# A transformer layer with routed experts: one-operation root seed, the clamp of the key norms folded into a product, the second norm's offset on another engine

**Profile.** One profiled execution on the slowest core, in us unless ns is written; L12 is line 12 of the kernel. 1 busy time (PEld: TensorE's weight loads), 2 busy tenths in 40 slices (PEclk: granted clock), 3 DMA queues, 4 the chain that ended last, 5 costly groups with the idle time before them and its releaser, 6 DMA issues. The chain is left out here.

```text
span 439.3 us, 8655 instructions
## 1 busy us (share of the span) xinstructions
PE 387.1 (88%) x2288; PEld 297.2 (68%) x2288; DVE 334.5 (76%) x987; ACT 201.7 (46%) x505; POOL 287.1 (65%) x354
## 2 busy tenths in 40 slices
PE   7867796778999999999988878888998998999885
PEld 3453363366687786976757656776887887888475
DVE  6779998895899999999999876454665666566635
ACT  4453334453546466464532353424554555555630
POOL 0145653858488887887878868672786787588600
PEclk8999998875999999999999899899999999999999
DMA  9800020100010000000000011132333333232197
GB/s 249 297 1 0 0 75 24 30 18 1 1 35 14 21 24 8 31 20 14 32 6 26 25 32 42 32 92 56 98 93 84 86 87 97 67 92 74 42 361 208
DMA packets 27808, 28.50 MB, mean 65 GB/s; under 512 B 4458, under 2 KB 21746, under 8 KB 27618
## 3 DMA queue, kind: packets, MB, share of 16 engines
q1 hardware_dynamic: 23442, 19.07, 14.6%
q0 software_dynamic: 4320, 8.89, 6.2%
HBM read 16.97 MB, written 12.03 MB: 66 GB/s over the span
## 5 line engine op out<-in xcount | busy, mean ns | idle before, releaser
L1221 POOL TENSOR_TENSOR qS<-S,qT 128x512 f32<-128x512 f32 x56 | 74.5, 1332 | 13.0 <-DVE S L1513 12.6
L1370 POOL DMA_INDIRECT y_dram<-S x71 | 70.7, 996 | 18.2 <-issue 16.7
L1243 POOL DMA_INDIRECT h_dram<-h,target_i x56 | 56.1, 1002 | 15.4 <-issue 14.8
L1785 DVE COPY qS<-ff 128x256 f32<-128x256 f32 x71 | 30.2, 425 | 41.5 <-PE ff L868 41.0
L1500 DVE TENSOR_TENSOR at<-at,khat 128x512 f32<-128x512 f32 x64 | 43.9, 690 | 3.7 <-PE at L584 2.9
L1170 ACT ACTIVATE S<-ff 128x256 f32<-128x256 f32 x71 | 27.2, 384 | 34.4 <-PE ff L861 34.4
L1513 DVE TENSOR_TENSOR_SCAN S<-decay,S,at 128x512 f32<-128x512 f32 x32 | 40.7, 1273 | 0.6
L583 PE MATMUL at<-vT_hi,spread_v 128*128 128x512 f32 x64 | 32.1, 501 | 9.2 <-DVE S L1513 7.6
L1513 DVE TENSOR_TENSOR_SCAN S<-decay,at 128x512 f32<-128x512 f32 x32 | 38.7, 1213 | 0.6
L1035 ACT ACTIVATE work<-ff 128x512 f32<-128x512 f32 x32 | 19.0, 594 | 39.8 <-PE ff L507 39.0
L859 PE MATMUL ff<-w_hi,vT_lo 128*128 x71 | 34.2, 482 | 3.2 <-issue 3.2
(11 more groups left out here) (272 smaller groups left out, 1032.2 us busy)
## 6 DMA issues: line engine op xcount, KB each, us to landing
S<-h_dram SPq DMA_DIRECT2D x71, 64.5 KB, 1.8
xall<-in_x SPq DMA_DIRECT2D x8, 256.0 KB, 5.4
work<-in_w13T SPq DMA_DIRECT2D x8, 256.0 KB, 2.6
w_hi<-y_dram SPq DMA_DIRECT2D x8, 256.0 KB, 4.9
w_lo<-y_dram SPq DMA_DIRECT2D x8, 256.0 KB, 5.6
out<-xall SPq DMA_DIRECT2D x8, 256.0 KB, 2.9
w_sb<-in_w2T SPq DMA_DIRECT2D x1, 1280.0 KB, 7.0
y_dram<-S POOLq DMA_INDIRECT x71, 2.3
```

Of the source, the lines that this page charges most:

```text
L1221: pool.tensor_tensor(qS[:, v, :], S[:, v, :], qT[:, b % 2, :], ALU.mult).then_inc(s_qS, 1)
L1243: pool.indirect_dma_start(out=h_dram[:, :], out_offset=bass.IndirectOffsetOnAxis(ap=target_i[:, b % 2, k, t:t + 1], axis=0), in_=token_row ...
L1370: pool.indirect_dma_start(out=y_dram[:, :], out_offset=bass.IndirectOffsetOnAxis(ap=rows[:, u, P:P + 1].bitcast(I32), axis=0), in_=y_sb[:, ...
L1785: dve.tensor_copy(t_GT[:, u % RING, :], ff[2 + u % 2][:, 0:HID]).then_inc(s_tGT, 1)
```

**Starting point.**

| what | value |
|---|---|
| time, median of 3 | 445.89 us (444.08 to 448.23) |
| the profiled execution, own time / span | 441.1 us / 439.3 us |
| PE busy | 387.1 us (88%) |
| VectorE (DVE) busy | 334.5 us (76%) |
| GpSimd (POOL) busy | 287.1 us (65%) |
| ScalarE (ACT) busy | 201.7 us (46%) |
| one steady period, 171.19 to 199.08 us | 27.89 us: PE 27.30, DVE 26.51, POOL 23.14, ACT 15.35 us busy |
| the routed experts, 296 to 420 us | 124 us: PE 116.39, DVE 72.94, POOL 86.38 us busy |

**Reference program.**

```python
h = _layernorm(x) * (1 + ca) + sa                 # x: (4, 1024, 128)
q, k, v = (_silu(h @ W.T).reshape(b, n, H, HD) for W in (Wq, Wk, Wv))   # H = 16, HD = 8
f = jax.nn.log_sigmoid(h @ Wf.T)
k = k / jnp.maximum(jnp.linalg.norm(k, axis=-1, keepdims=True), EPS_NORM)   # EPS_NORM = 1e-12
# scan over the tokens: S = exp(f) * S + k v^T ; o = q S
o = o * sigmoid(h @ Wg1.T @ Wg2.T)
o = (o - mean(o)) / jnp.sqrt(var(o) + 1e-5) * ln_w
x = x + ga * (o @ Wo.T)
h = _layernorm(x) * (1 + cb) + sb                 # the second norm
# two shared experts and the best 2 of 8 routed ones, each silu(h @ w1.T) * (h @ w3.T) @ w2.T
x = x + gb * (shared + sum of the two weighted routed experts)
```

**Change tried.** The seed of the reciprocal root was two VectorE operations on integers, a shift and a multiply-add; it is now one multiply-add of the bits by -0.5, so each root has 9 dependent operations and not 10. The clamp of the squared key norms by 1e-24 ahead of the root is gone; the product of the keys with the widened roots takes the minimum with 1e12 in the same operation. The offset `nmr2` of the second norm, one VectorE operation after the roots, is now two GpSimd operations: the mean times -1, and that times the root. They are put at fixed places of GpSimd's queue.

```diff
 def rsqrt(dve, link, y, x, t, s):
-    link(dve.tensor_scalar(t.bitcast(I32), x.bitcast(I32), 1, None, ALU.logical_shift_right))
-    link(dve.tensor_scalar(y.bitcast(I32), t.bitcast(I32), -1, RSQRT_SEED, ALU.mult, ALU.add))
+    link(dve.tensor_scalar(y.bitcast(I32), x.bitcast(I32), -0.5, float(RSQRT_SEED), ALU.mult, ALU.add))
     link(dve.tensor_tensor(t, x, y, ALU.mult))
...
-RSQRT_STEPS = 10
+RSQRT_STEPS = 9
...
+            def negate_mean(b):
+                wait(pool, s_st, 2 * b + 2)
+                wait(pool, s_st2, b)
+                pool.tensor_tensor(nmean2[:, :], mv2[:, :, 0], minus[:, :], ALU.mult).then_inc(s_nmean2, 1)
+
+            def offset_2(b, chains):
+                wait(pool, s_nmean2, b + 1)
+                wait(pool, s_xn2, b)
+                wait(pool, s_rs, RSQRT_STEPS * chains)
+                pool.tensor_tensor(nmr2[:, :], nmean2[:, :], rstd2[:, :], ALU.mult).then_inc(s_st2, 1)
...
 (GpSimd, period(i))
                 on(scatter, i - 3, 0, 2)
+                on(negate_mean, i - 2)
                 on(query, i, 1)
...
                 on(scatter, i - 3, 3, 4)
+                on(offset_2, i - 2, i + 2)
                 on(query, i, 3)
...
                 on(split_v, i + 1)
+                if i == NB - 1:
+                    negate_mean(i - 1)
+                    offset_2(i - 1, i + 3)
 (GpSimd, drain())
                 split_h2(b)
-                scatter(b, 1, 5)
+                negate_mean(c)
+                scatter(b, 1, 2)
+                offset_2(c, NB + 4)
+                scatter(b, 2, 5)
...
 (VectorE)
-            def late_variances(a, b):
+            def late_variances(a, b, norms):
+                dve.wait_ge(s_n2, norms)
...
-            def clamp_norms(b):
-                wait(dve, s_n2, b + 1)
-                wait(dve, s_musq, b - 1)
-                dve.tensor_scalar(x_sq[:, 0:NT * H], x_sq[:, 0:NT * H], 1e-24, None, ALU.max).then_inc(s_n2c, 1)
...
-                dve.tensor_tensor(khat[:, b % 2, :], abank[:, :], kT[:, :], ALU.mult).then_inc(s_khat, 1)
+                dve.scalar_tensor_tensor(khat[:, b % 2, :], abank[:, :], 1e12, kT[:, :], ALU.min, ALU.mult).then_inc(s_khat, 1)
...
-            def offset_2(b):
-                wait(dve, s_xn2, b)
-                dve.scalar_tensor_tensor(nmr2[:, :], mv2[:, :, 0], -1.0, rstd2[:, :], ALU.mult, ALU.mult).then_inc(s_st2, 1)
```

More of the change, by code:

```diff
@@ L202, in build @@
         mv2 = sb("mv2", [P, NT, 2])
+        nmean2 = sb("nmean2", [P, NT])
+        minus = sb("minus", [P, NT])
         nmr2 = sb("nmr2", [P, NT])
@@ L298, in build @@
         s_n2 = sem("s_n2")
-        s_n2c = sem("s_n2c")
         s_norm = sem("s_norm")
@@ L318, in build @@
         s_st2 = sem("s_st2")
+        s_nmean2 = sem("s_nmean2")
         s_xn2 = sem("s_xn2")
@@ L1272, in gain_w2 @@
                         .then_inc(s_w2g, 1)
+            def negate_mean(b):
[7 more added lines that the diff above has]
+                pool.tensor_tensor(nmr2[:, :], nmean2[:, :], rstd2[:, :], ALU.mult).then_inc(s_st2, 1)
+            pool.memset(minus[:, :], -1.0)
             pool.memset(gather_v[:, :, :], 0.0).then_inc(s_gather, 1)
@@ L1543, in roots @@
             def roots(n, a, z, norms, ovars, vars2):
-                wait(dve, s_n2c, norms)
+                wait(dve, s_n2, norms)
                 wait(dve, s_varc, ovars)
@@ L1640, in product @@
                 dve.tensor_tensor(hidden(b, n), pair_of(b, n)[1][:, :], silu[:, n % NC, :], ALU.mult).then_inc(s_G, 1)
-            clamp_norms(0)
             roots(0, 0, NT * H, 1, 0, 0)
@@ L1657, in first_period @@
                 update(0, 3)
-                clamp_norms(1)
                 scan(0, 3)
-                late_variances(2 * NT, 3 * NT)
+                late_variances(2 * NT, 3 * NT, 2)
                 roots(1, 0, NSQ + NT, 2, 0, -1)
@@ L1698, in period @@
                 on(o_variance, i - 1)
-                on(clamp_norms, i + 1)
                 if i == 1:
-                    late_variances(3 * NT, NB * NT)
+                    late_variances(3 * NT, NB * NT, 3)
                 roots(i + 1, 0, NSQ + (NLATE if i == 1 else 0), min(i + 2, NB), i, i - 1)
@@ L1704, in period @@
                     late_offsets(3 * NT, NB * NT)
-                on(offset_2, i - 2)
                 on(residual, i - 1)
@@ L1723, in period @@
                     roots(i + 2, NT * H + NT, NSQ, NB, i, i)
-                    offset_2(i - 1)
                 on(product, i - 2, 1)
@@ L1744, in drain @@
                 roots(NB + 3, NT * H + NT, NSQ, NB, NB, NB)
-                offset_2(c)
                 product(b, 0)
```

**Estimate beforehand.** TensorE was taken to bound the steady periods, busy 27.30 of 27.89 us. The terms -1.2 + 0.3 + 1.1 summed to about 0.2 us; the likeliest case was put at 445.3 us, range 441.5 to 449.0.

**After the run.** New time over old: 1.0091, so slower.

The changed kernel took 446.42 us (median of 42 executions) against 444.51 us for the kernel before (42 executions). The ratio is 1.0091, 95% interval 1.0061 to 1.0121: slower by about 4 us. Medians and means here are over all executions, while each ratio with its interval compares only the fast executions of two kernels, those less than 1.5% above the kernel's own fastest, so that a ratio can differ from that of the medians. The mean of all executions is 447.25 us against 444.67 us, slower as well. Single executions of each kernel spread over 13 to 19 us, and the granted clock of TensorE goes with them: the changed kernel took 440.7 us in an execution with a mean clock of 0.957, and 453.6 us in one with 0.917.

The account below looks back on a forecast made before the run.

Parts of the forecast that it names:

- The sizes of the operations: VectorE, whole kernel: one operation of 0.24 us per 72-column root, a clamp about that size, offset 0.46 us; near 7 us.
- The gain of the beginning: First norms, first root, periods 0 and 1: they hold about 2 us of VectorE's saving, 1.2 us expected as gain.
- a faster VectorE gains nothing in a steady period: Steady periods of 27.89 us: TensorE is busy for 27.30, so VectorE waits longer at the turn and the period stays.
- Four or five periods give nothing: Steady periods: VectorE's saving leaves their length unchanged, so no gain comes from them.
- The steady term: Steady periods: their share of the forecast sum, put at 0.
- A loss of 0.3 us: Period 2: the offset stands behind a weight split on GpSimd and comes later, a loss of about 0.3 us.
- The stall of GpSimd in the last period: Last period: GpSimd reaches the offset at 249.3 us and waits for a root ending at 254.0, some 1.1 us less after.
- the last rows: Drain: the last split and the last scatters that follow it come about 1.1 us later.
- The routed experts and the final sum: After the drain: the routed experts, 124 us, were claimed to be untouched.
- the strongest way to the slower side: Drain: late GpSimd queries and splits hold TensorE up 3 to 4 us, lower clock, 450.5 us; over 1% slower: 0.12.
- the likeliest case: Whole kernel: 445.3 us, as VectorE may carry more of its saving into the drain; within 1%: 0.74.

**Why the prediction was wrong.**

The main cause: the offset of the second norm, moved to GpSimd, makes the split of the experts' input (`h2T_lo`) late in every steady period, and TensorE waits for it. The trace of the changed kernel has 1.9 us of this wait in four steady periods, where the kernel before has none, and a steady period of 28.29 us and not 27.90 us. With the split moved one scatter earlier in GpSimd's queue, and all else as changed, 0.1 us of each wait of 0.5 us is left, the period is 27.89 us, and the ratio to the kernel before falls from 1.0091 (1.0061 to 1.0121) to 1.0004 (0.9959 to 1.0049). With one idle operation of 0.83 us put ahead of the split in the kernel before, and nothing else touched, the period is 28.28 us and the ratio 1.0112 (1.0058 to 1.0165). Both show more than the 1 to 2 us that the waits themselves make up; the rest of the loss goes with TensorE's clock.

Point by point:

- The sizes of the operations were right: the durations of VectorE's operations add up to 6.7 us less, where near 7 us were forecast, and its busy time fell by 4.8 us. The gain of the beginning was forecast as 1.2 us and was too small: a scan of period 0 starts 1.9 us earlier, and where the steady periods begin the lead is 4.5 us (109.40 against 113.89 us), of which a part is the clock's in this pair of traces. With the seed and the clamp changed and the offset left on VectorE, the lead there was 1.6 us.
- That a faster VectorE gains nothing in a steady period was right. With the seed and the clamp changed and the offset left on VectorE, the period is 27.88 us against 27.90 us, since TensorE sets it.
- "Four or five periods give nothing" is the step that failed. The forecast asked only whether the saving of VectorE lies on the path, and not what the same change takes from GpSimd there. GpSimd had 0.42 us to give in front of the split, in which it waited for ScalarE. The split's end had nothing to give: the matmul that needs it started 0.1 us later, and it does so too where TensorE waits for it. The change took more: a negation of 0.21 us, an offset of 0.19 us, and a wait of about 0.5 us for the root ahead of it. What was over, nearly 0.5 us, is the wait of TensorE in each period (0.43 to 0.54 us), and the periods grew by 0.13 to 0.39 us. The steady term, put at 0, was about +1 us: the lead of the changed kernel fell from 4.5 us (113.89 against 109.40 us) to 3.6 us (197.83 against 194.21 us) over three periods, and the fourth added 0.1 us.
- A loss of 0.3 us was forecast in period 2, where the offset stands behind a weight split. It cannot be told apart: the lead grew by 1.5 us from the start of this period to its end, with different clocks in it.
- The stall of GpSimd in the last period came as foreseen, 4.58 us long, and with it the last rows were forecast to come 1.1 us later. With the two last queries put ahead of the offset the stall was 1.38 us and the ratio 1.0108, no better than 1.0091, so the stall has no cost that can be measured. But the stretch from 194.21 us to the first scatter of the last block cost 4.5 us and not 1.1 us: 3.6 us of lead became 0.9 us of delay, while the clock was low. This and the gain of the beginning are the two largest gaps between the forecast's sum and the traces.
- The routed experts and the final sum were forecast as untouched. They took 1.7 us more in this pair of traces, with a half-clock stretch at 420 to 425 us where nothing of the change acts.
- The clock was named as the strongest way to the slower side, with TensorE held up in the drain as its reason. It did carry much of the loss. Between 240 and 280 us TensorE ran at 1.2 GHz for about 17 us, against 4 us before, and over all executions the granted clock was 0.942 against about 0.96. But the reason was another: the kernel with most of the stall taken away had the same low clock (0.944), and the one with the earlier split had most of it back (0.956).
- The forecast's terms added up to +0.2 us, or 446.1 us, and it then put the likeliest case at 445.3 us, below the kernel before, because VectorE might carry more of its saving into the drain. No row stood behind this step, and the change went the other way. That the measured 446.42 us lies close to that sum is luck (the kernel before came to 444.51 us in the same comparison, and not to the 445.89 us that the sum starts from): the gain of the beginning was larger than forecast, the losses in the steady periods and the drain were larger too, and the two differences partly cancelled.

How much of the loss goes with the clock can be seen in the single executions. A straight line through the 44 executions of the changed kernel with a recorded clock (mean granted clock against time) falls by 2.5 us for each 0.01 of clock, and those through the two sets of the kernel before (29 and 17 executions) by 2.8 and 2.2 us. At a clock of 0.955 the lines give 443.9 us for the changed kernel and 445.2 and 444.6 us for the kernel before. So at equal clock the changed kernel is not the slower one: the gain of its beginning is then at least as large as its waits, and the lower clock, 0.942 against 0.959 to 0.963, goes with its whole loss. This is a correlation; it does not say what lowers the clock.

What stays open is how some tenths of a microsecond of waiting in the steady periods lead to more half-clock stretches later, in the drain. In the steady periods the granted clock of the changed kernel is 1.00. Ahead of its long stretch from 240 us TensorE had waited 1.30 and 0.87 us for the second norm; in the kernel before it had waited 1.87 and 0.87 us at the same places, and its stretch was about a third as long. So the length of the waits alone does not decide it. With seven idle matmuls in these waits and that of the drain the clock over all executions rose to 0.954, and the ratio was 1.0058, with an interval that reaches 1.0107. The Trainium skill, "TensorE: Matmul & The Clock Gate", Part 1, says that the clock gate's look at activity runs freely and is not tied to the start of the kernel. The spread of single executions of one kernel, 440.7 us at a clock of 0.957 to 453.6 us at 0.917, agrees with that; where the timeline falls against it was not measured here.

The faster VectorE may not be free of this either. With the offset back on VectorE the ratio was 1.003 (0.9974 to 1.0087) at a clock of 0.949: the stretch of period 0 from one split of `hT` to the next was 1.5 us shorter (21.81 against 23.33 us), and no gain from it can be measured in the time. That this is the clock's doing was not shown.

**What to carry to other kernels.**

Before moving an operation to another engine, find in that engine's queue the next result that the bounding engine reads, and compare its slack (the idle time in front of it, plus how far its end lies ahead of the reader beyond the handoff) with all that the move adds, the wait for the operand included. Here 0.42 us of slack met 0.9 us of work and wait. A queue in fixed order passes such a wait to everything behind it, and moving the needed result ahead of one unrelated scatter gave back 0.9%. And a saving on an engine that only shares the bound is worth testing alone: here no gain from it could be measured (ratio 1.003, 0.9974 to 1.0087).

**What the runs showed of the hardware that was not expected.**

- TensorE's granted clock fell to half after waits as short as 1.30 and 0.87 us, with 0.7 us of matmuls between them, and then stayed there for about 10 us (240 to 251 us) although TensorE was busy for 11.79 of the 12 us from 240 us. In the kernel before, after 1.87 and 0.87 us, it stayed for about 3.5 us. Why the two differ was not tested.
- The offset on VectorE took 0.46 us on average for 128x4 elements, with single ones between 0.16 and 0.85 us; the product on GpSimd took 0.195 us on average, and never more than 0.203 us.
- One of the added matmuls of 128x512 on `float32` constants stands in the trace as two records 0.43 us apart, at full clock too; a 128x512 matmul of the experts is one record, with a pitch of 0.23 us at full clock.
